# A graph network layer on one core: the record fields stay in PSUM for VectorE, and the own row moves to another bank

### Which function is being tuned?

```python
x = x + gnn(layernorm(x), edge_index, edge_weight, W1, b1, W2, b2)
x = x + ffn(layernorm(x)[None], router_w, w1, b1, w2, b2)[0]

def gcn_layer(h, W, b):          # twice
    h = h @ W.T + b
    msg = norm * h[row]          # norm = dinv[row] * edge_weight * dinv[col], self loops with weight 1
    out = jax.ops.segment_sum(msg, col, num_segments=n)
    return jax.nn.relu(out)

def moe(tokens):                 # 8 experts, the top 2 weighted
    out = tokens
    for e in range(E):
        h = gelu(tokens @ w1[e] + b1[e])
        out = out + combine[:, e:e + 1] * (h @ w2[e] + b2[e])
    return out
```

### Which lines change?

The SBUF tile of the fields and ScalarE's copy into it are gone. The turned fields take a PSUM bank (bank 4) alone, and VectorE's one-hot operations read them there; TensorE turns the next fields once the last one-hot of the tile before is done. The turned own row, which shared bank 4, moves to bank 2, where it takes the same columns as the turned table row, beside the product; it waits for the readers of both. In the group with s % 3 = 1, turning a dense row and copying it for the self loops come one batch earlier.

```diff
@@ -1698,7 +1698,6 @@
             record = part("records", [PAIRS, P, FIELDS])
             record_at = part("record_at", [PAIRS, 1], I32)
             pair_w = part("pair_weights", [PAIRS, 2, P])
-            fields = part("record_fields", [P, FIELDS, PAIRS])
             relu_t, biased, table_row, own_row, summed = [buf_a[:, k, :] for k in range(5)]
             e = edge_groups("first", table_1, 0, w_near_1, SLOTS, store.ring)
 
@@ -1709,7 +1708,6 @@
             s_record = sem("records_gathered")
             s_pair_w = sem("pair_weights_ready")
             s_field_t = sem("fields_turned")
-            s_field = sem("fields_ready")
             s_high = sem("high_hot_ready")
             s_hot = sem("build_operands_ready")
             s_built = sem("blocks_built")
@@ -1726,8 +1724,9 @@
             s_gt = sem("near_rows_turned")
             s_loop = sem("near_self_loops")
             s_store = sem("near_table_stored")
-            own_p, field_p = bank[4][:, 0:D], bank[4][:, D:2 * D]
-            product_p, row_p, apply_p = bank[2][:, 0:D], bank[2][:, D:2 * D], bank[5][:, 0:D]
+            field_p, apply_p = bank[4][:, 0:FIELDS * PAIRS], bank[5][:, 0:D]
+            fields = field_p.rearrange("p (f q) -> p f q", f=FIELDS)
+            own_p, row_p, product_p = bank[2][:, 0:D], bank[2][:, 0:D], bank[2][:, D:2 * D]
             build_banks = (bank[3], bank[6], bank[7])
 
             def build_bank(j, b, side):
@@ -1781,27 +1780,21 @@
                     nc.vector.scalar_tensor_tensor(pair_w[:, odd, :], record[:, :, 2], node[:, bass.ds(m, 1)],
                                                    record[:, :, 3], ALU.is_equal, ALU.mult).then_inc(s_pair_w, 1)
 
-            def pe_fields(pe, i, j, owns):
+            def pe_fields(pe, i, j):
+
                 d = i * 3 + j
                 pe.wait_ge(s_pair_w, d * 2 + 2)
-                wait_for(pe, s_summed, owns)
-                wait_for(pe, s_field, d)
+                wait_for(pe, s_hot, d * (2 * BATCHES))
                 pe.sem_inc(s_turn, 1)
                 for f, field in enumerate((record[:, :, 0], record[:, :, 1], pair_w[:, 0, :], pair_w[:, 1, :])):
                     last = nc.tensor.transpose(field_p[:, f * PAIRS:(f + 1) * PAIRS], field, ident[0:PAIRS, 0:PAIRS])
                 last.then_inc(s_field_t, 1)
 
-            def act_fields(act, i, j):
-                d = i * 3 + j
-                act.wait_ge(s_field_t, d + 1)
-                wait_for(act, s_hot, d * (2 * BATCHES))
-                nc.scalar.activation(fields[:].rearrange("p f q -> p (f q)"), field_p, ACT.Copy).then_inc(s_field, 1)
-
             def dve_hot(dve, i, j, b):
                 d = i * 3 + j
                 k, pairs = b % 2, slice(b * DENSE_BATCH, (b + 1) * DENSE_BATCH)
                 if b == 0:
-                    dve.wait_ge(s_field, d + 1)
+                    dve.wait_ge(s_field_t, d + 1)
 
                 wait_for(dve, s_built, d * (2 * BATCHES) + (2 * b - 2))
                 nc.vector.tensor_tensor(high_hot[:, k], bc(iota[:, 0:TILES].unsqueeze(1), [P, DENSE_BATCH, TILES]),
@@ -1872,11 +1865,13 @@
                 wait_for(sp, s_own_t, own)
                 sp.dma_start(own_row, table_1[bass.ds(m * P, P), :]).then_inc(s_own, 16)
 
-            def pe_own(pe, r, fielded):
+            def pe_own(pe, r):
+
                 if r.dense is None:
                     pe.wait_ge(s_own, r.own * 16 + 16)
-                    pe.wait_ge(s_field, fielded)
                     wait_for(pe, s_summed, r.m)
+                    wait_for(pe, s_v, r.q)
+                    wait_for(pe, s_loop, r.loops)
                     for k in range(HALF):
                         last = nc.tensor.transpose(own_p[:, k * P:(k + 1) * P], own_row[:, k * P:(k + 1) * P], ident[:])
                     last.then_inc(s_own_t, 1)
@@ -1976,9 +1971,9 @@
                         dense = rows_in(i, s - 1)
                         dve_hot(dve, i, j, 5)
                         e.dve_add(dve, g)
-                        dve_hot(dve, i, j, 6)
                         if dense:
                             dve_self_loops(dve, dense)
+                        dve_hot(dve, i, j, 6)
                         dve_hot(dve, i, j, 7)
                     if s % 3 == 2:
                         if r:
@@ -2002,8 +1997,6 @@
                         act_relu(act, r)
                     for b in built:
                         act_block(act, i, j, b)
-                    if s % 3 == 2:
-                        act_fields(act, *dense_after(i, j, 1))
                     if r:
                         act_row(act, r)
 
@@ -2022,17 +2015,17 @@
                         dense = rows_in(i, s - 1)
                         pe_build(pe, i, j, 3)
                         e.pe_turn(pe, g)
-                        pe_build(pe, i, j, 4)
                         if dense:
                             pe_row(pe, dense)
+                        pe_build(pe, i, j, 4)
                         pe_build(pe, i, j, 5)
                     if s % 3 == 2:
                         if r:
-                            pe_own(pe, r, i * 3 + (1 + j))
+                            pe_own(pe, r)
                         pe_build(pe, i, j, 6)
                         pe_build(pe, i, j, 7)
                         e.pe_turn(pe, g)
-                        pe_fields(pe, *dense_after(i, j, 1), i * 3 + j)
+                        pe_fields(pe, *dense_after(i, j, 1))
                         if r:
                             pe_product(pe, r)
                         pe_apply_start(pe, i, j)
@@ -2104,7 +2097,6 @@
 
                 @block.scalar
                 def _(act):
-                    act_fields(act, 0, 0)
                     bodies(act, act_body)
                     for k, g in enumerate(finals):
                         e.act_copy(act, g)
@@ -2120,19 +2112,19 @@
 
                 @block.tensor
                 def _(pe):
-                    pe_fields(pe, 0, 0, 0)
+                    pe_fields(pe, 0, 0)
                     bodies(pe, pe_body)
                     for k, g in enumerate(finals):
                         e.pe_sum(pe, g)
                         if k == 2:
-                            pe_own(pe, first, DENSE_1 + 1)
+                            pe_own(pe, first)
                         e.pe_turn(pe, g)
                         if k == 0:
                             pe_product(pe, dense)
                         if k == 2:
                             pe_product(pe, first)
                             pe_row(pe, first)
-                    pe_own(pe, last, DENSE_1 + 1)
+                    pe_own(pe, last)
                     pe_product(pe, last)
                     pe_row(pe, last)
 
```

### Where does the old version spend its time?

The page is one execution under the profiler, slowest core; times in us unless marked ns, Lnnn a source line. Parts: engine busy times, 40 slices in busy tenths (PEclk is TensorE's granted clock), DMA queues, the critical chain, the costliest instruction groups (busy, mean ns, idle before and its releaser), DMA issues.

```text
span 2875.5 us, 61722 instructions
## 1 busy us (share of the span) xinstructions
PE 2641.0 (92%) x22088; PEld 2326.4 (81%) x22088; DVE 1323.7 (46%) x3224; ACT 995.0 (35%) x2061; POOL 2059.9 (72%) x1991
## 2 busy tenths in 40 slices
PE   4859999999999999989859999999999999999987
PEld 3649888898888888889648888888888888888876
DVE  8244454645546464454414444444444444444443
ACT  2522332423323232332203334343333434333343
POOL 3157777777777777777677777777777777777773
PEclk8769999999999999999879999999999999999999
DMA  5134444353534444444675555555555555554542
GB/s 166 59 101 151 147 139 156 100 193 93 191 98 158 136 141 149 141 144 148 205 251 163 149 153 151 151 156 148 160 144 158 151 151 152 153 162 143 150 115 63
DMA packets 192396, 419.86 MB, mean 146 GB/s; under 512 B 63000, under 2 KB 113824, under 8 KB 190196
## 3 DMA queue, kind: packets, MB, share of 16 engines
q0 software_dynamic: 94128, 257.16, 30.6%
q1 hardware_dynamic: 78579, 142.59, 14.9%
q10 hardware_dynamic: 19536, 17.86, 1.9%
HBM read 345.12 MB, written 72.33 MB: 145 GB/s over the span
## 4 chain that ended last, share of the span: by engine, by line
POOL 36%; issue 12%; PE 2%; POOLq 0%; DMA 0%; ACT 0%; DVE 0%; ACTq 0%
POOL ring L1614 36%; PE bank L2186 1%; PE bank L1373 0%; PE bank L1354 0%; DMA ring<-table,idx 0%; POOLq L93 0%; POOLq L1612 0%; PE bank L1657 0%; PE bank L1667 0%; POOLq L2295 0%; POOLq L2255 0%; ACT L1311 0%; DVE buf_a L1381 0%; PE bank L2174 0%; ACT hidden L1364 0%
## 5 line engine op out<-in xcount | busy, mean ns | idle before, releaser
L1614 POOL DMA_INDIRECT ring<-table,idx x1936 | 2001.0, 1034 | 640.5 <-issue 583.9
L1864 PE MATMUL bank<-adjacency_tile,rows 128*128 128x128 f32 x4704 | 537.8, 276 | 0.0
L1864 PEld LDWEIGHTS bank<-adjacency_tile,rows 128*128 128x128 f32 x4704 | 534.7, 194 | 0.0
L1825 PE MATMUL bank<-weights_by_block,source_low_hot 128*128 128x98 f32 x3072 | 390.3, 282 | 64.7 <-ACT adjacency_tile L1839 31.0
L1825 PEld LDWEIGHTS bank<-weights_by_block,source_low_hot 128*128 128x128 f32 x3072 | 369.5, 197 | 97.1 <-ACT adjacency_tile L1839 34.8
L1373 PE MATMUL bank<-moe_w_sb,hidden 128*128 128x256 f32 x1568 | 413.9, 389 | 2.6 <-ACT hidden L1364 2.6
L1354 PE MATMUL bank<-buf_a,moe_w_sb 128*128 128x128 f32 x3136 | 414.2, 278 | 0.0
L1354 PEld LDWEIGHTS bank<-buf_a,moe_w_sb 128*128 128x128 f32 x3136 | 394.6, 192 | 10.2
L1644 ACT ACTIVATE sum_rows<-bank 128x256 f32<-128x256 f32 x176 | 67.4, 383 | 905.4 <-PE bank L1657 905.4
L1364 ACT ACTIVATE hidden<-bank,moe_b_sb 128x128 f32<-128x128 f32 x784 | 239.6, 364 | 405.6 <-PE bank L1354 405.0
L2186 PE MATMUL bank<-adjacency_piece,rows 128*128 128x128 f32 x3136 | 373.5, 276 | 0.0
(11 more groups left out here) (211 smaller groups left out, 1862.0 us busy)
## 6 DMA issues: line engine op xcount, KB each, us to landing
adjacency<-adjacency_tile SPq DMA_DIRECT2D x16, 3136.0 KB
adjacency_piece<-adjacency SPq DMA_DIRECT2D x80, 512.0 KB, 3.8
ring<-table,idx POOLq DMA_INDIRECT x1936
adjacency_piece<-adjacency SPq DMA_DIRECT2D x16, 576.0 KB, 3.8
rows<-in_x SPq DMA_DIRECT2D x7, 896.0 KB, 12.2
table<-rows SPq DMA_DIRECT2D x7, 896.0 KB, 4.1
buf_a<-table SPq DMA_DIRECT2D x49, 128.0 KB
table<-buf_a ACTq DMA_DIRECT2D x49, 128.0 KB
```

What stands on the lines that cost most here:

```text
L1614: nc.gpsimd.indirect_dma_start(ring[:, g.slot * GROUP + c, :], None, table, bass.IndirectOffsetOnAxis(ap=idx[:, layer, g.lane, c:c + 1], a ...
L1825: last = nc.tensor.matmul(build_bank(j, b, side)[:, w * 2 * TILES:(w + 1) * 2 * TILES], low_hot[:, b % 2, q], spread_w[:, b % 2, q].rearra ...
L1864: last = nc.tensor.matmul(apply_p[:, k * P:(k + 1) * P], rows[:, h, k * P:(k + 1) * P], adjacency[:, h, :], start=False, stop=(h == TILES ...
```

### What were the times without the change?

| what | value |
|---|---|
| median of 3 runs | 2877.14 us (2874.94 to 2883.86) |
| profiled execution, its own time | 2877.03 us |
| span of the profile | 2875.5 us |
| TensorE matmul busy | 2641.0 us (92%) |
| TensorE weight load busy | 2326.4 us (81%) |
| VectorE busy | 1323.7 us (46%) |
| ScalarE busy | 995.0 us (35%) |
| GpSimd busy | 2059.9 us (72%) |
| mean DMA rate | 146 GB/s |

### Faster or slower?

The edit hardly moved the run time (-0.36%).

The changed kernel took 2863.22 us (median of 6, 2860.35 to 2864.73), the kernel before 2874.35 us (median of 6, 2869.52 to 2883.86): ratio 0.9964, 95% interval 0.9953 to 0.9974. That is 0.36% or some 10 us less. The median of before now stands on three more runs than the 2877.14 us shown above. The profiled execution took 2862.12 us, its span is 2860.0 us.

What follows compares the result with a forecast made beforehand. TensorE was taken to set the pace in layer 1's 24 dense steps, with GpSimd nearly full. Copy about nothing, PSUM reads free, gathers' returned waits: 0 to 15 us saved, 5 likeliest, giving 2872 us (2850 to 2886).

Steps and rivals of the forecast that it cites:

- gathers get up to 0.18 us shorter beside the one-hots, if operands in SBUF slow them: Layer 1: a GpSimd gather takes 1.142 us beside the one-hots, 0.966 us in layer 2; 33 gathers a step could shorten.
- in the loop TensorE does not wait for GpSimd, so GpSimd only waits longer: Dense steps of layer 1: TensorE sets the pace, so faster gathers only make GpSimd wait longer for free slots.
- 6 us a step: GpSimd's possible gain in each dense step of layer 1: 33 gathers, each up to 0.18 us shorter.
- what comes back is the 6.8 us of ring waits and as much again in the first steps and the turns of the loop, 5 us likeliest: Layer 1: TensorE's 6.8 us waiting for gathers' DMA, 300 to 1450 us, plus as much elsewhere; total saving 0 to 15 us.
- a PSUM operand costs VectorE nothing: VectorE's one-hots: no price on PSUM seen; 1.04 ns an element, and the PSUM add's 152 ns offset like the other's.
- The rival at 2900 us: One-hots: a PSUM broadcast operand costs 24 operations a step 60 ns each, two thirds reaching TensorE, 23 us; slower had 0.12.
- ScalarE's copy is worth about nothing: Layer 1, 300 to 1450 us: 22 copies of 0.383 us removed, 8.4 us in all, covered by 26 us of apply matmuls.

### Why was the prediction right in direction and too small?

The prediction took 5 us off the 2877.14 us then known: 2872 us (2850 to 2886), with "within 0.3%" as the likeliest case at 0.5 and "faster by over 0.3%" at 0.38. Measured were 2863.22 us, 0.36% under before (interval 0.26 to 0.47%): inside the range, on the faster side, and a gain of some 10 us, about twice the 5 us.

**The main cause.** VectorE's one-hot operations had both inputs in SBUF, and a gather of GpSimd that began inside one of 1024 elements took 1.71 us in the middle case (0.97 to 1.92 us) and not 0.95 us; with the one input moved to PSUM such gathers take 0.96 us at most. That matters where TensorE has to wait for GpSimd, and in the dense steps of layer 1 this is the first body, while the ring of gathered rows is filled for the first time. With PSUM reads in the first body alone, the copy kept, the whole kernel gained 6.9 us (ratio 0.9976, 0.9967 to 0.9985), and with layer 2 left out 8.1 us (1445.07 to 1436.98 us); the whole change gained 11.3 us there. In the traces of the 1445.07 and the 1436.98 us kernel the last gather of the third group is issued 46.8 and 41.6 us after the first gather, so 5.2 us sooner, the first apply (the matmuls with the first finished adjacency tile) starts 6.1 us earlier, and the fourth 8.9 us. Over all eleven traces the first apply is 6.5 us earlier in the mean, with no overlap. VectorE's own operations became 21 ns a batch shorter, about 0.5 us over the first body, too little to be the cause.

**Step: gathers get up to 0.18 us shorter beside the one-hots, if operands in SBUF slow them.** Right: the mean fell from 1.131 to 0.960 us between 300 and 1450 us, and with the reads put back to SBUF it was 1.137 us and the time that of before (ratio 1.0003, 0.9993 to 1.0013). The Trainium skill states the mechanism ("SBUF — State Buffer", section "Who interferes with whom"): a VectorE instruction with two SBUF inputs contends with a GpSimd instruction that reads SBUF, one with at most one SBUF input does not. The trace agrees: 1.41 us before and 0.95 us after for a gather that began inside a one-hot of the same batch. The same section of the Trainium skill reports a probe in which `tensor_tensor` did not stall DMA, and infers that descriptor generation needs the write interface alone; for these indirect gathers the runs show otherwise, and the measurement decides.

**Step: in the loop TensorE does not wait for GpSimd, so GpSimd only waits longer.** Right, and the reason why 6 us a step came to so little: GpSimd's waits for TensorE grew from 35.2 to 148.1 us. PSUM reads in the loop alone gave 1.7 us (-1.1 to 4.6) in the whole kernel and 0.6 us with layer 2 left out. Taking most of the lead away from GpSimd again, by a 1.6 us fill ahead of each group in the loop, cost nothing with layer 2 left out (1432.43 us against 1433.80 us); in the whole kernel it gave 2865.15 us, which decides nothing.

**Step: what comes back is the 6.8 us of ring waits and as much again in the first steps and the turns of the loop, 5 us likeliest.** This is the term that was mis-sized, and it looked at the wrong waits. The 6.8 us between 300 and 1450 us are two waits at 1429 and 1431 us, behind the last dense tile, and they are still 6.6 us in the changed kernel: they gave nothing back. What came back is in the first body, from 165 to 224 us, from where the prediction had no number. There TensorE waited 19.9 us for the ring's DMA in the kernel before, and the first body alone brought 6.9 us in the whole kernel and 8.1 us without layer 2. That the guess for these steps had the right order is luck. TensorE's clock was not thought of: granted 0.60 from 165 to 215 us and 0.92 in the 50 us behind it, and with the faster gathers 0.64 and 0.99 (the two kernels of 1445.07 and 1436.98 us). The lead grows by 2.8 us over the next three tiles there, which do the same work; over all traces by 1.1 us in the mean, so what the clock gives is small and not settled. The turns of the loop bring nothing that could be shown.

**Step: a PSUM operand costs VectorE nothing.** Right, but not by its argument, which drew a line through an add with a PSUM operand (285 ns) and a comparison from SBUF (1219 ns) and took the equal offset of both as the sign: a line through two points gives both the same offset, whatever PSUM costs. The measurement shows it: the one-hot of 1024 elements took 1219 ns from SBUF and 1213 ns from PSUM. The rival at 2900 us, 60 ns more for each, fell.

**Step: ScalarE's copy is worth about nothing.** Not measured by itself. The two runs that keep it, first body and loop, add up to 8.6 us by their ratios, the change, which drops it, to 10.3 us, within their intervals; with layer 2 left out it is 8.7 and 11.3 us. The 1.7 and 2.6 us between can be the copy, or chance.

**What stays open.** The traces of whole kernels give the loop more than the times do: from first to last apply 1154.0 and 1154.7 us with PSUM reads in the loop, 1158.3 us with them and GpSimd made late, 1161.5 to 1164.4 us in the three with SBUF reads there. The tiles with a turn of the loop show it too: 51.2 and 51.5 us in the mean, 51.9 us with GpSimd late, and 52.1 to 52.2 us. With layer 2 left out it is 1156.1 to 1160.3 us against 1157.4 and 1162.5 us, and the turns are alike, 51.6 to 51.8 us. A loop part of 1 to 3 us fits all times; neither its way nor whether it is more than chance was shown, and the missing copy was not tried alone as its source.

### What carries over to other kernels?

VectorE can hold up GpSimd by where its operands lie, and not only by how much it works: moving the small broadcast operand of a VectorE operation to PSUM freed GpSimd by 0.17 us a gather, at no price on VectorE. What that is worth is decided by who waits for the freed engine, so look for the stretch where the bottleneck starves for it, here the 50 us in which the ring is first filled, and not at the total (over 100 us freed, 10 us gained). For parts of 0.2% it helps to time a kernel that ends behind the stage in question, with the ranges beside the medians (1.6 to 7.3 us here), and a gain is not split by a single pair of traces: here the pair gave 19 us to layer 1, the times without layer 2 gave 11.3 us.

### What did the runs show of the hardware?

- The slowdown goes one way: a gather that began inside a one-hot of 1024 elements with both inputs in SBUF took 1.71 us in the middle case and not 0.95 us. The one-hots did not change: in the kernel before 163 of them began while a gather was running and 31 while none was, and both sorts took 1219 ns (1213 ns with a PSUM operand).
- It hangs on when the gather begins: in the kernel before the one that began at 186.06 us, 0.14 us ahead of a one-hot of 392 elements and well ahead of that of 1024, took 0.94 us, and the next, which began inside the latter, 1.41 us.
- TensorE's granted clock was 0.60 of 2.4 GHz, a mixture of 1.2 and 2.4 GHz, from 165 to 215 us with waits for the ring (layer 1 alone, all reads from SBUF), and 0.92 in the next 50 us; with a filling 5 us shorter it was 0.64 and then 0.99. In all eleven traces the second value is 0.92 to 0.95 with slow gathers in the first body and 0.97 to 1.00 with fast ones; the first, 0.60 to 0.64 and 0.64 to 0.71, does not part them.
- Layer 2 is paced by GpSimd: 1055 gathers behind 1500 us in the kernel before, with about 0.30 us of issue ahead of each and no wait for any engine. From its first to its last gather it took 1391.0 us in one execution (reads put back to SBUF) and 1399.0 us in another (the loop alone), with the same code and gathers of 961 and 968 ns. VectorE's placement operations there still have both inputs in SBUF; that they make this spread is a guess, and was not tried.
